# Feed-forward of a small vision tower in 7 groups of 448 tokens, with two chunks scaled by one DVE instruction

## The edit

The feed-forward alone now walks over SPANS = 7 groups of U = 448 tokens; the stages ahead of it keep 8 groups of 392. The routing weights lie as [128, 2, 3136] instead of by group, so that a group of 448 can be cut from them. DVE scales two chunks with one instruction, from two neighbouring PSUM banks (1792 results), and TensorE waits for that once in two chunks. The down product comes 8 chunks after the up product instead of 6. The last group now ends in the even sum bank, so the loops' ends move.

```diff
...
 GI = IMAGES // GROUPS
 T = GI * N
 TOKENS = IMAGES * N
+U = 448
+SPANS = TOKENS // U
 PATCH, SIDE, CH = 16, 7, 3
 K_CONV = 960
 KC = 8
...
         eps_conv, eps_ln, ln_shift, b2_sum = (cols[:, i:i + 1] for i in range(4))
         residual = sb("residual", [128, TOKENS])
         normed = sb("normed", [128, TOKENS])
-        scales = sb("scales", [128, GROUPS, 2 * T])
+        scales = sb("scales", [128, 2, TOKENS])
         w1_hi = sb("w1_hi", [128, FC * D], F32R)
         w1_lo = sb("w1_lo", [128, FC * D], F32R)
 
...
 
                 def keep_scales(g, i):
                     act.wait_ge(spread_done, 2 * g + i + 1)
-                    nc.scalar.activation(scales[:, bass.ds(g, 1), i * T:i * T + T], psum[:, spread_bank(g, i), 0:T].unsqueeze(1), ACT.Copy).then_inc(scales_done, 1)
+                    nc.scalar.activation(scales[:, i, bass.ds(g * T, T)], psum[:, spread_bank(g, i), 0:T], ACT.Copy).then_inc(scales_done, 1)
 
                 def slot(g, j, odd):
                     if exists(before(g, j, 1)):
...
         with ExitStack() as own:
             DEPTH = 4
             HIDDEN = 8
-            LEAD = 6
+            LEAD = 8
             SPLIT_EVERY = 4
             f_hi = sb("f_hi", [128, TOKENS], F32R, own)
             f_lo = sb("f_lo", [128, TOKENS], F32R, own)
             w2_sb = sb("w2_sb", [128, FC, D], F32, own)
-            scaled = sb("scaled", [128, DEPTH, 2 * T], F32, own)
-            act_out = sb("act_out", [128, DEPTH, 2 * T], F32, own)
-            hidden = sb("hidden", [128, HIDDEN, T], F32, own)
-            hidden_hi = sb("hidden_hi", [128, 2, T], F32R, own)
-            hidden_lo = sb("hidden_lo", [128, 2, T], F32R, own)
+            scaled = sb("scaled", [128, DEPTH, 2 * U], F32, own)
+            act_out = sb("act_out", [128, DEPTH, 2 * U], F32, own)
+            hidden = sb("hidden", [128, HIDDEN, U], F32, own)
+            hidden_hi = sb("hidden_hi", [128, 2, U], F32R, own)
+            hidden_lo = sb("hidden_lo", [128, 2, U], F32R, own)
             w2_hi = sb("w2_hi", [128, FC // SPLIT_EVERY, D], F32R, own)
             w2_lo = sb("w2_lo", [128, FC // SPLIT_EVERY, D], F32R, own)
-            result = sb("result", [128, T], F32, own)
+            result = sb("result", [128, U], F32, own)
             last_diag = sb("last_diag", [QT, 8, QT], F32, own)
 
             W2_PARTS = 8
...
                     n = FC * g + c
                     if c == 0:
                         pe.wait_ge(f_split, g + 1)
-                    if not (isinstance(g, int) and n < DEPTH):
-                        pe.wait_ge(scaled_done, n - DEPTH + 1)
-                    xs = bass.ds(g * T, T)
-                    to = psum[:, c % DEPTH, 0:T]
+                    if c % 2 == 0 and not (isinstance(g, int) and n < DEPTH):
+                        pe.wait_ge(scaled_done, FC // 2 * g + c // 2 - 1)
+                    xs = bass.ds(g * U, U)
+                    to = psum[:, c % DEPTH, 0:U]
                     ws = slice(c * D, c * D + D)
                     pe.matmul(to, w1_hi[:, ws], f_hi[:, xs], start=True, stop=False)
                     pe.matmul(to, w1_hi[:, ws], f_lo[:, xs], start=False, stop=False)
...
                 def down(g, c, odd):
                     if c == 0 and not (isinstance(g, int) and g < 2):
                         pe.wait_ge(result_done, g - 1)
-                    to = psum[:, SUM[odd], 0:T]
+                    to = psum[:, SUM[odd], 0:U]
                     if in_parts(c):
                         part = part_count(g, c)
                         if isinstance(g, int) and g == 0:
...
                         else:
                             down(g, c - LEAD, odd)
 
-                with pe.Fori(1, GROUPS - 2, 2) as g:
+                with pe.Fori(1, SPANS - 1, 2) as g:
                     group(g, 1)
                     group(g + 1, 0)
-                group(GROUPS - 1, 1)
                 for c in range(FC - LEAD, FC):
-                    down(GROUPS - 1, c, 1)
+                    down(SPANS - 1, c, 0)
 
             @block.vector
             def _(dve):
                 def split(g):
-                    here = bass.ds(g * T, T)
+                    here = bass.ds(g * U, U)
                     nc.vector.tensor_copy(f_hi[:, here], normed[:, here]).then_inc(f_hi_done, 1)
                     dve.wait_ge(f_hi_done, g + 1)
                     nc.vector.tensor_tensor(f_lo[:, here], normed[:, here], f_hi[:, here].bitcast(F32), ALU.subtract).then_inc(f_split, 1)
 
                 def scale(g, c):
                     n = FC * g + c
-                    if c == 0 and isinstance(g, int) and g == LAST:
+                    if c == 1 and isinstance(g, int) and g == SPANS - 1:
                         dve.wait_ge(scales_done, 2 * GROUPS)
                     dve.wait_ge(up_done, n + 1)
                     if not (isinstance(g, int) and n < DEPTH):
                         dve.wait_ge(gelu_done, n - DEPTH + 1)
-                    nc.vector.tensor_tensor(scaled[:, c % DEPTH, :].rearrange("p (i t) -> p i t", i=2),
-                                            psum[:, c % DEPTH, 0:T].unsqueeze(1).broadcast_to([128, 2, T]),
-                                            scales[:, bass.ds(g, 1), :].rearrange("p a (i t) -> p (a i) t", i=2),
+                    pair = slice(c % DEPTH - 1, c % DEPTH + 1)
+                    nc.vector.tensor_tensor(scaled[:, pair, :].rearrange("p c (i t) -> p c i t", i=2),
+                                            psum[:, pair, 0:U].unsqueeze(2).broadcast_to([128, 2, 2, U]),
+                                            scales[:, :, bass.ds(g * U, U)].unsqueeze(1).broadcast_to([128, 2, 2, U]),
                                             ALU.mult).then_inc(scaled_done, 1)
 
                 def low_w2(w):
...
                     dve.wait_ge(down_done, FC * (g + 1))
                     if not (isinstance(g, int) and g == 0):
                         dve.wait_ge(stored, 16 * g)
-                    nc.vector.scalar_tensor_tensor(out=result[:, :], in0=psum[:, SUM[odd], 0:T], scalar=b2_sum,
-                                                   in1=residual[:, bass.ds(g * T, T)], op0=ALU.add, op1=ALU.add).then_inc(result_done, 1)
+                    nc.vector.scalar_tensor_tensor(out=result[:, :], in0=psum[:, SUM[odd], 0:U], scalar=b2_sum,
+                                                   in1=residual[:, bass.ds(g * U, U)], op0=ALU.add, op1=ALU.add).then_inc(result_done, 1)
 
                 def chunk(g, c):
-                    scale(g, c)
+                    if c % 2 == 1:
+                        scale(g, c)
                     if isinstance(g, int) and g == 0 and c % SPLIT_EVERY == 2:
                         low_w2(c // SPLIT_EVERY)
                     at = c - LOW_LAG
...
 
                 def group(g, odd, more=True):
                     for c in range(FC):
-                        if c == LEAD + 1:
+                        if c == LEAD + 2:
                             finish(g - 1, 1 - odd)
                         chunk(g, c)
                         if c == FC // 2 and more:
                             split(g + 1)
 
-                with dve.Fori(1, GROUPS - 2, 2) as g:
+                with dve.Fori(1, SPANS - 3, 2) as g:
                     group(g, 1)
                     group(g + 1, 0)
-                group(GROUPS - 1, 1, more=False)
-                low_hidden(GROUPS - 1, FC - 1)
-                finish(GROUPS - 1, 1)
+                group(SPANS - 2, 1)
+                group(SPANS - 1, 0, more=False)
+                low_hidden(SPANS - 1, FC - 1)
+                finish(SPANS - 1, 0)
 
             @block.scalar
             def _(act):
                 def gelu(g, c):
                     n = FC * g + c
-                    act.wait_ge(scaled_done, n + 1)
+                    act.wait_ge(scaled_done, FC // 2 * g + c // 2 + 1)
                     if not (isinstance(g, int) and n < DEPTH):
                         act.wait_ge(hidden_done, n - DEPTH + 1)
                     nc.scalar.activation(act_out[:, c % DEPTH, :], scaled[:, c % DEPTH, :], ACT.Gelu,
...
                     if c in (SPREAD_AT, SPREAD_AT + 1):
                         i = c - SPREAD_AT
                         act.wait_ge(spread_done, 2 * LAST + i + 1)
-                        nc.scalar.activation(scales[:, LAST, i * T:i * T + T], psum[:, SPREAD[i], 0:T], ACT.Copy).then_inc(scales_done, 1)
-                with act.Fori(1, GROUPS) as g:
+                        nc.scalar.activation(scales[:, i, LAST * T:LAST * T + T], psum[:, SPREAD[i], 0:T], ACT.Copy).then_inc(scales_done, 1)
+                with act.Fori(1, SPANS) as g:
                     for c in range(FC):
                         chunk(g, c)
-                high_hidden(GROUPS - 1, FC - 1)
+                high_hidden(SPANS - 1, FC - 1)
 
             @block.gpsimd
             def _(pool):
...
                     pool.wait_ge(gelu_done, n + 1)
```

(12 more changed lines are left out.)

## What the kernel has to compute

```python
top_p, _top_i = jax.lax.top_k(probs, K)              # K = 2
top_p = top_p / jnp.sum(top_p, axis=-1, keepdims=True)
out = jnp.zeros_like(x)
for i in range(K):
    w_in = x * top_p[..., i:i + 1]
    h = gelu(jnp.einsum('btd,edf->ebtf', w_in, W1) + b1[:, None, None, :])
    out = out + jnp.einsum('ebtf,efd->btd', h, W2) + b2_sum
h = h + out
```

## Where the time went without the edit

| what | value |
| --- | --- |
| time, median of 3 runs | 678.13 us (677.29 to 678.73) |
| span of the profiled execution | 675.4 us |
| PE busy | 607.7 us (90%) |
| DVE busy | 538.3 us (80%) |
| ACT busy | 486.0 us (72%) |
| POOL busy | 498.2 us (74%) |
| stretch 520 to 560 us: PE, DVE, POOL, ACT busy | 39.61, 38.16, 36.64, 34.44 us |
| stretch 520 to 560 us: granted TensorE clock | 1.00 |

### Its profile

One profiled execution on the slowest core, in us unless ns is written; L12 is line 12 of the kernel. 1 busy time (PEld: TensorE's weight loads), 2 busy tenths in 40 slices (PEclk: granted clock), 3 DMA queues, 4 the chain that ended last, 5 costly groups with the idle time before them and its releaser, 6 DMA issues. The chain is left out here.

```text
span 675.4 us, 14545 instructions
## 1 busy us (share of the span) xinstructions
PE 607.7 (90%) x4358; PEld 467.3 (69%) x4390; DVE 538.3 (80%) x882; ACT 486.0 (72%) x820; POOL 498.2 (74%) x471
## 2 busy tenths in 40 slices
PE   2599966899889898998987899999999999999997
PEld 1255535777777777777755678787878878787885
DVE  4332225798888888888866999999999999999996
ACT  0055654677767777677756688888888888888895
POOL 6231113998778787787833789898989999898996
PEclk9699986999999999999997999999999999999999
DMA  8877800000000000000003000000000000000000
GB/s 200 227 195 209 218 22 1 1 2 2 1 2 2 1 1 0 0 0 1 3 2 124 0 2 13 0 13 1 12 0 0 12 0 12 0 12 0 12 1 12
DMA packets 9219, 22.29 MB, mean 33 GB/s; under 512 B 1276, under 2 KB 2428, under 8 KB 9180
## 3 DMA queue, kind: packets, MB, share of 16 engines
q1 hardware_dynamic: 7776, 18.80, 10.2%
q10 hardware_dynamic: 1404, 2.98, 1.8%
HBM read 20.17 MB, written 1.61 MB: 32 GB/s over the span
## 5 line engine op out<-in xcount | busy, mean ns | idle before, releaser
L1275 POOL TENSOR_TENSOR hidden<-act_out 128x392 f32<-128x392 f32 x256 | 276.1, 1096 | 49.6 <-ACT act_out L1233 43.7
L1233 ACT ACTIVATE act_out<-scaled,vec 128x784 f32<-128x784 f32 x256 | 237.7, 946 | 47.6 <-POOL hidden L1275 24.0
L1170 DVE TENSOR_TENSOR scaled<-psum,scales 128x784 f32<-128x784 f32 x256 | 243.6, 969 | 14.8 <-PE psum L1106 9.3
L1125 PE MATMUL psum<-hidden,w_sb 128*128 128x392 f32 x384 | 157.0, 491 | 0.0
L1104 PE MATMUL psum<-f_hi,w_hi 128*128 (+1 forms) x256 | 144.4, 564 | 2.8 <-DVE f_lo L1161 2.2
L1106 PE MATMUL psum<-f_hi,w_lo 128*128 (+1 forms) x256 | 87.8, 343 | 0.0
L1105 PE MATMUL psum<-f_lo,w_hi 128*128 (+1 forms) x256 | 87.6, 342 | 0.0
L884 DVE TENSOR_TENSOR term<-psum,const 128x392 f32<-128x392 f32 x128 | 68.1, 563 | 19.8 <-PE psum L601 18.6
L1125 PEld LDWEIGHTS psum<-hidden,w_sb 128*128 128x128 f32 x384 | 70.3, 188 | 0.8
L1104 PEld LDWEIGHTS psum<-f_hi,w_hi 128*128 128x128 f32 x256 | 48.9, 191 | 30.0 <-DVE f_lo L1161 2.3
L1105 PEld LDWEIGHTS psum<-f_lo,w_hi 128*128 128x128 f32 x256 | 49.1, 192 | 25.8
(11 more groups left out here) (157 smaller groups left out, 1220.8 us busy)
## 6 DMA issues: line engine op xcount, KB each, us to landing
patch<-in_patches SPq DMA_DIRECT2D x28, 367.5 KB, 4.3
shifts<-in_shifted_w SPq DMA_DIRECT2D x4, 600.0 KB, 12.8
scales<-in_w SPq DMA_DIRECT2D x8, 256.0 KB, 4.7
w_sb<-in_w SPq DMA_DIRECT2D x8, 256.0 KB, 5.6
out<-result SPq DMA_DIRECT2D x8, 196.0 KB, 1.9
patch<-in_patches ACTq DMA_DIRECT2D x4, 367.5 KB, 13.3
scales<-in_w_qkv ACTq DMA_DIRECT2D x1, 768.0 KB, 24.8
const<-in_consts ACTq DMA_DIRECT2D x1, 329.5 KB, 21.4
```

Source lines behind the costliest of these rows:

```text
L1125: pe.matmul(to, w2_sb[:, c, :], hidden[:, c % HIDDEN, :], start=(c == 0), stop=False).then_inc(down_done, 1)
L1170: nc.vector.tensor_tensor(scaled[:, c % DEPTH, :].rearrange("p (i t) -> p i t", i=2), psum[:, c % DEPTH, 0:T].unsqueeze(1).broadcast_to([1 ...
L1233: nc.scalar.activation(act_out[:, c % DEPTH, :], scaled[:, c % DEPTH, :], ACT.Gelu, bias=vec[:, V_B1 + c:V_B1 + c + 1]).then_inc(gelu_done, 1)
L1275: nc.gpsimd.tensor_tensor(hidden[:, c % HIDDEN, :], act_out[:, c % DEPTH, 0:T], act_out[:, c % DEPTH, T:2 * T], ALU.add).then_inc(hidden_d ...
```

## Forecast, written ahead of the run

TensorE was taken to bound the feed-forward (some 301 us), with GpSimd forbidding much below 285. TensorE's chunks made 286; the forecast was about 293 plus 2 of drain, 6 us less in all: 672 us, range 665 to 680.

## Timing with the edit

Slower: a run takes 8.1% more time than it did.

The kernel took 734.06 us (733.35 to 735.89), beside 677.71 us for the kernel before: a ratio of 1.081, 95% interval 1.078 to 1.084. It is 56 us slower, where 6 us less were forecast. The profiled execution's span is 731.6 us.

The account below looks back on a forecast made before the run.

Parts of the forecast that it names:

- faster by 6 us: Whole kernel: feed-forward at about 293 us plus 2 of drain, 6 us less in all; chance of faster 0.77.
- The time of 672 us: Whole kernel: the predicted time, range 665 to 680 us.
- the forecast of 293 us for the feed-forward: Feed-forward with 448 tokens: about 293 us, plus 2 us of drain, against some 301 us before.
- the 286: Feed-forward on TensorE: 224 chunks at a mean of 1.28 us, if the up step stays at 0.19 us.
- A DVE pair should take about 2.0 us: DVE's scaling in the feed-forward: 112 pairs, 224 us for 248 before, leaving room for its other work.
- weight loading sets the step of the up products: TensorE's up products: 0.18 us apart, each weight load 0.19 us, so loading, not columns, sets the step.
- columns set the step: Rival, TensorE: everything grows by 8/7, only its waits are saved; part of the 682 us case, chance of slower 0.13.
- not 15: TensorE in the feed-forward: 286 us instead of some 301, 15 us less, if loading sets the step.
- GpSimd's adds would grow from 1098 ns to about 1.24 us: GpSimd in the feed-forward: 278 us of work, which alone forbids much below 285 us.
- the banks might come free too late behind each split: Rival, two chunks per scaling: 0.5 to 1 us lost six times, part of the 682 us case; chance of slower 0.13.
- the lag of 8 removes TensorE's waits for the low half: TensorE in the feed-forward: its six waits of up to 0.7 us for the low half go.

## Review

### Why the prediction was wrong

The main cause: DVE's own queue became the path, because scaling two chunks at once put its small step for the low half (`hidden_lo`) at a bad moment. ScalarE makes the high half only after both Gelus of the pair that DVE has just scaled, 1.98 + 0.56 us, while DVE's next pair takes 2.0 us; so DVE stood 0.66 us in the period looked at, 27.7 us in all. And it was released 0.24 us after GpSimd had begun an add, and was held until that add ended: 1383 ns (median) instead of 615. Four chunks then took 5.90 us, where TensorE needs 5.31 (4 x 1.328, from the kernel that scales single chunks). With one line changed, the high half made one Gelu earlier, pairs and all else kept, the kernel took 699.2 us for 734.06, and `hidden_lo` 615 ns. With single chunks, groups of 448 and lag 8 kept, it took 672.65 us. Most of the loss hung on the holding: with pairs and order kept and the low half made from one PSUM and one SBUF operand (a stand-in for the real one), DVE still waited, but nothing held it, and the six groups behind the first took 249.4 us, against 248.3 with single chunks and 290.7 with the change.

Point by point:

- That the change would be faster by 6 us: wrong, by 62 us. The time of 672 us was that of the same kernel without the pairs (672.65), whose TensorE is busy 40.0 of 40 us. That the two agree is luck: the forecast of 293 us for the feed-forward was set between 286 and 301 without a sum, and the 286 rested on a step of the weight loading that did not hold.
- "A DVE pair should take about 2.0 us, 112 times, 224 us for 248 before, which leaves room for its other work." This is the step that failed. The pair was right (2011 ns, 222.5 us in all); the room was not there, because the other work, for which the prediction had no sum, did not keep its old durations. `hidden_lo` took 71.0 us in the whole span, not 56 x 0.62 = 35; the wait ahead of it went from 2.5 us to 27.7; the copy into `f_hi` went from 354 ns in the kernel before to 1339 (376 with single chunks), and `f_lo` from 1196 to 1352 (626 with single chunks). An estimate from these rows: two scalings and a `hidden_lo` of 0.61 us make 4.55 of the 5.31 us that four chunks have; 0.66 us of waiting would still have fitted, but not with 0.77 us of holding beside it. The sum looked at DVE's load and not at the order of its queue: in what order it waits, and for an answer to which of its own steps.
- What holds `hidden_lo`, which the prediction did not think of, is an operand's place: made from one PSUM and one SBUF operand it took 624 ns, and the kernel, with that stand-in, 691.9 us. The Trainium skill, page "SBUF — State Buffer", section "Who interferes with whom", says that a DVE instruction with two SBUF inputs contends with a GpSimd instruction that reads SBUF, and that the one that comes second blocks fully. The trace agrees: `hidden_lo` ended 0.48 us after the add that was running when it started.
- That weight loading sets the step of the up products, so that longer rows would be free: wrong. With 448 tokens these products start 0.20 us apart against 0.18 with 392, while a load stays at 0.19. A plain chunk starts 1.37 us after the one before it with single chunks, against 1.19 in the kernel before (medians): both grow by about 8/7, as the columns do, so TensorE gained nothing from longer rows; the prediction's rival, that columns set the step, is what the runs show. With single chunks 224 chunks take 298 us (1.328 each), against 303 for 256 before (1.183 each, from the spacing of the groups' sums). So TensorE had 5 us to give, not 15; that is about as much as the 6.1 us that its matmuls waited for the low half before (the lag was not tried alone).
- That GpSimd's adds would grow from 1098 ns to about 1.24 us: they took 1.21 (8/7 would be 1.25). They are not the path.
- That the banks might come free too late behind each split, as the way to a slower kernel: the right direction, but the price (682 us) was far too low, since the splits come once in a group and `hidden_lo` eight times. Behind the first group the two-bank hand-over itself costs little: with the low half from PSUM TensorE was busy 199.0 of 200 us with pairs.
- That the lag of 8 removes TensorE's waits for the low half: right; none of them stands among the kernel's waits from 440 to 680 us, nor among those with single chunks from 440 to 640 us.

Where the 61 us between pairs and single chunks lie in the profiled executions: 42.4 us in the six groups behind the first (290.7 for 248.3), and 18.9 us by the end of the first group, 2.9 of them already ahead of the feed-forward, where the two kernels are the same. Of the 42.4 the one-line shift of the high half returns 34.5. The 7.9 that stay lie in the groups in which DVE splits the next group's input: with that shift each of these takes 44.2 us, with single chunks 42.5, while the last group, which splits nothing, takes 35.3 and 35.7. Both instructions of the split are long there (1340 and 1357 ns); that their length is the cause was not tried alone. In the first group DVE waited 10.5 us for the high half of the down weights, again ScalarE's answer to the scaling just done; DVE's step moved behind the next scaling, with the earlier high half, took the kernel from 699.2 to 690.8 us. What makes the rest of the first group long was not isolated. DVE waits in it 9.5 us for TensorE's up products (2.7 with single chunks), so the hand-over of two banks while the pipeline fills stays possible there.

### What to carry to other kernels

When instructions are merged, price not only the merged ones but every small step that stands behind them in the same queue: ask which engine releases it, and after which of your own steps. A lag that is counted in chunks (2 and 4) is no longer the same distance when work comes in pairs. A wait in a steady loop is also a clock: it fixes the moment at which the next instruction meets another engine's access to SBUF, in every period again.

### What was not expected of the hardware

- The meeting sets when `hidden_lo` ends. In the kernel after, 48 of the 56 start while an add of GpSimd runs, and each of them ends 0.48 to 0.49 us after that add; the other 8 take 0.61 to 0.63 us. So the same 448 elements and the same operands took 1383 ns (median of 56) in one order and 615 ns in another, though GpSimd was busy more of the time in the second (171.7 of 200 us) than in the first (180.7 of 240).
- A plain copy with one SBUF input is held as well: behind the first group, with single chunks, `f_hi` starts some 1.24 us into an add and takes 376 ns, with pairs it starts 0.33 us into one and takes 1339 ns; it ends 0.25 to 0.31 us behind the add in both. The same section of that page of the Trainium skill says that copies and casts can enter a mode that takes the pair of ports shared with GpSimd; the trace agrees by these numbers.
- The loss goes both ways. From 440 us on, the adds of the kernel after that start while a `hidden_lo` runs took 1.42 us (median of 44), the others 1.15. With the earlier high half `hidden_lo` mostly comes first, and 41 adds behind it took 1.39 us.
- The granted clock fell at times: its mean was 0.91 from 480 to 520 us of the kernel after, with TensorE busy 35.8 of 40 us, but 1.00 from 440 to 480 us with 35.3, and 1.00 in every such stretch from 440 to 640 us with single chunks. It is no cause of its own: the groups leave PSUM 50.2 us apart at either, 50.9 around the 0.91.
